# Unread full-width products beside the first tile's score products in a second attention

### Which function is being tuned?

```python
def _L1_xattn_ref(q, k, v, gamma):
    h = 8
    qh = q.reshape(B, h, dq, Lq)      # B = 32, dq = 8, Lq = 256
    kh = k.reshape(B, h, dq, Lk)
    vh = v.reshape(B, h, dv, Lk)
    qk = jnp.einsum('bhdq,bhdl->bhql', qh, kh) * scale
    sm = jax.nn.softmax(qk, axis=-1)
    ret = jnp.einsum('bhql,bhdl->bhdq', sm, vh)
    return gamma * ret.reshape(B, Dv, Lq)
...
x = x + jnp.tanh(g_xattn[1]) * _L1_xattn_ref(_layernorm(x, axis=-1), ctx_2048, ctx_2048, L1_xattn_gamma)
```

### What does the change do?

In the step in which tile 0's scores are made, and in no other, each of the 16 units is preceded by two products of 128x128 weights and 512 columns of `kop[0]`. They write the PSUM buffers of the transposed scores, which hold nothing yet; nothing reads the result, and the first real product into a buffer starts a new sum. The score products and their waits are as before.

```diff
         LAG = 3
+        FILL = 2
         FIRST = Step(0, 0, 1)
...
+                def keep_going(u):
+
+                    for c in range(FILL):
+                        pe.matmul(st_ps[u % 2][:], lhsT=kop[0][:, c % 2, 0:P], rhs=kop[0][:, 0:2].rearrange("p g n -> p (g n)"),
+                                  start=True, stop=True)
+
                 for u in range(UNITS):
                     j, k = divmod(u, 2)
...
                         elif k == 0:
                             after(pe, smax_ready, v.plus(-1), PAIRS, PAIRS - 1 + j)
+                        if v.known and v.n == 0:
+                            keep_going(u)
                         for q in range(2):
                             mm = pe.matmul(s_ps[j % 2][:, k, q * D:(q + 1) * D], lhsT=qop[v.slot][0:MROW, u // 4, u % 4, q * P:(q + 1) * P],
                                            rhs=kop[v.slot][0:MROW, u // 4], start=True, stop=True)
```

### What does the profiler show before the change?

The page is one execution under the profiler, slowest core; times in us unless marked ns, Lnnn a source line. Parts: engine busy times, 40 slices in busy tenths (PEclk is TensorE's granted clock), DMA queues, the critical chain, the costliest instruction groups (busy, mean ns, idle before and its releaser), DMA issues. The chain is left out here.

```text
span 783.5 us, 16203 instructions
## 1 busy us (share of the span) xinstructions
PE 640.9 (82%) x4878; PEld 501.4 (64%) x4878; DVE 498.7 (64%) x858; ACT 420.8 (54%) x852; POOL 285.9 (36%) x383
## 2 busy tenths in 40 slices
PE   4788879999997699999999999977985269999200
PEld 3677757898886566666666666636874159999200
DVE  3878867788878767887788877843661124444123
ACT  3888843443445287778778777773630104555100
POOL 3455561322245734333444344222037400000375
PEclk9999969999998799999999999996997569999755
DMA  4444472000002433343333334100012222433254
GB/s 143 122 114 134 121 252 90 1 1 0 0 22 56 140 111 100 111 108 99 93 113 105 102 90 119 43 3 0 1 41 103 72 67 82 125 123 106 79 153 129
DMA packets 67998, 68.02 MB, mean 87 GB/s; under 512 B 10356, under 2 KB 64212, under 8 KB 67956
## 3 DMA queue, kind: packets, MB, share of 16 engines
q1 hardware_dynamic: 62724, 53.19, 23.3%
q0 software_dynamic: 5232, 14.29, 5.9%
HBM read 37.43 MB, written 29.75 MB: 86 GB/s over the span
## 5 line engine op out<-in xcount | busy, mean ns | idle before, releaser
L1347 DVE TENSOR_REDUCE a_smax<-a_s 128x4 f32<-128x1024 f32 x128 | 154.5, 1209 | 47.7 <-PE a_s L1281 47.4
L1181 ACT ACTIVATE a_prob<-a_st 128x512 f32<-128x512 f32 x256 | 144.4, 591 | 35.1 <-PE a_st L1269 33.9
L1269 PE MATMUL a_st<-qop,kop 128*128 128x256 f32 x512 | 120.7, 318 | 1.0 <-ACT a_prob L1181 0.8
L1269 PEld LDWEIGHTS a_st<-qop,kop 128*128 128x128 f32 x512 | 77.2, 189 | 60.3 <-ACT a_prob L1181 44.6
L1281 PE MATMUL a_s<-kop,qop 127*128 127x256 f32 x512 | 104.7, 290 | 5.6 <-DVE a_smax L1347 3.3
L1281 PEld LDWEIGHTS a_s<-kop,qop 127*128 127x128 f32 x512 | 80.8, 196 | 7.1 <-DVE a_smax L1347 4.0
L1238 PE MATMUL a_pv<-a_prob,a_vt 128*32 128x256 f32 x1024 | 81.6, 391 | 0.7 <-ACT a_pv_sb L1166 0.7
L805 POOL TENSOR_TENSOR f_hs_lo<-f_kept,f_hs_hi 128x512 fp32r<-128x512 f32 x32 | 41.3, 1322 | 85.9 <-ACT f_hs_hi L755 85.9
L1908 POOL DMA_INDIRECT qop<-expert_rows,r_slot x16 | 16.0, 1001 | 103.4 <-issue 103.4
L122 PE MATMUL f_bank<-f_xt_hi,w_hi 128*128 128x512 f32 x128 | 51.6, 403 | 1.2 <-DVE w_raw L847 0.6
L123 PE MATMUL f_bank<-f_xt_lo,w_hi 128*128 128x512 f32 x128 | 51.0, 398 | 0.0
(11 more groups left out here) (253 smaller groups left out, 1649.5 us busy)
## 6 DMA issues: line engine op xcount, KB each, us to landing
kop<-kop_rows SPq DMA_DIRECT2D x128, 48.0 KB
qop<-qop_rows SPq DMA_DIRECT2D x128, 48.0 KB
sorted_rows<-x_all SPq DMA_DIRECT2D x1, 5120.0 KB, 17.4
e_xs<-sorted_rows SPq DMA_DIRECT2D x40, 128.0 KB, 2.2
expert_rows<-e_y SPq DMA_DIRECT2D x40, 128.0 KB, 1.8
kop_rows<-k_hi SPq DMA_DIRECT2D x32, 128.0 KB, 2.3
qop_rows<-q_hi POOLq DMA_DIRECT2D x30, 128.0 KB, 2.5
x_all<-in_x SPq DMA_DIRECT2D x4, 512.0 KB, 5.3
```

The costliest lines, as they stand in the source:

```text
L1181: act.activation(prob[:, u % 8], st_ps[u % 2][:], ACT.Exp, scale=SCALE1).then_inc(prob_ready, 1)
L1269: mm = pe.matmul(st_ps[u % 2][:, c * D:(c + 1) * D], lhsT=kop[t.slot][:, u // 4, c * P:(c + 1) * P], rhs=qop[t.slot][:, u // 4, u % 4], st ...
L1347: dve.tensor_reduce(smax[:, v.slot, 2 * j:2 * j + 2].rearrange("p u q -> p (u q)"), s_ps[j % 2][:].rearrange("p u (q n) -> p (u q) n", q=2 ...
```

### How long did it take before?

| | us |
|---|---|
| median of 3 executions (779.19 to 781.78) | 781.7 |
| the profiled execution's own time | 785.19 |
| its span in the profile | 783.5 |
| TensorE busy, share of the span | 640.9, 82% |
| VectorE busy | 498.7, 64% |
| ScalarE busy | 420.8, 54% |
| GpSimd busy | 285.9, 36% |
| score products of all 16 tiles, busy | 104.7 |
| transposed score products, busy | 120.7 |
| reductions of the scores on VectorE, busy | 154.5 |

### What was expected?

VectorE's reductions were taken to set the step's pace, so fillers save little; one to three pairs at the lower clock add 1 to 3 us, partly absorbed by ScalarE waits, 1 us net: 782.7 us, range 780.0 to 786.0.

### Faster or slower?

The edit hardly moved the run time (+0.38%).

The changed kernel took 785.08 us (median of 35 executions, 782.28 to 786.35) against 782.15 us before (35 executions, 777.43 to 786.58): a ratio of 1.0038, 95% interval 1.0026 to 1.0050, or 2.9 us. On another chip it was 785.13 against 781.89 us, 1.0036 (1.0018 to 1.0055).

A forecast was written before the change was run, and what follows sets the result against it.

The forecast's parts named there:

- 1 us was forecast: Second attention, tile 0's step: one to three pairs at the lower clock add 1 to 3 us, partly absorbed; 1 us net.
- VectorE sets the pace of this step: Second attention's first step, kernel before: VectorE does eight reductions of 1.2 us nearly end to end from 263.40.
- a full clock can therefore win next to nothing: Same step: fillers can only win the gaps of 0.2 us between reductions, under 1 us in all.
- the eight products ahead of the wait are free: Eight fillers fall before TensorE's wait for the first reduction, idle from 261.6 to 264.7, and cost nothing.
- the clock would fall and come back sooner: Tile 0's step: the clock falls again after the idle time; denser work brings it back 3 to 6 us sooner.
- The price of a pair at the full clock: Behind the wait: 4 x 0.1 + 4 x 0.2 = 1.2 us per pair of units, the reduction's own pace.
- one to three pairs were expected at the lower clock: Behind the wait: one to three pairs at 2.4 us each add 1 to 3 us.
- six pairs of 1.2 us from 264.6: Full-clock case behind the wait: six pairs end near 272.2, and the saving is at most 0.5 us.
- six pairs at 2.4 in place of 1.3 us: Strongest slower case: clock low through all of the step, 6 us, 788 us; slower by over 0.5% given 0.13.
- the waits for ScalarE in the next step: Step after tile 0's: these waits absorb some of the added 1 to 3 us, leaving 1 us net.

### Why the time rose by 2.9 us where 1 us was forecast

**The main cause, as far as it is shown.** The 24 unread products (fillers) that stand behind TensorE's wait for the first reduction take TensorE's time in a step in which VectorE sets the pace, and make TensorE the slower of the two. A pair of units takes TensorE 1.42 us with them, at the full clock, and VectorE's reduction of the pair 1.23 us. The next step began 13.7 us after TensorE's restart, against 12.2 us. Of this 1.5 us, 1.3 us reached the restart of TensorE in the next stage, and some 0.7 us more went there to a lower clock that lasted longer (below, read from the traces): together the 2.0 us by which the first indirect store of the sorted rows came late, in both traces of the change. With only the eight fillers ahead of the wait the kernel took 781.58 us against 783.07 us (ratio 0.9986), no slower than before. With the 24 alone it took 788.6 us against 782.63 us (1.0069), in part perhaps by a stall of VectorE of 3.1 us that stands in that run's trace and not in those of the change. With all 32 at half the width it took 782.69 us (0.9992), so their number is not what costs.

**That this delay is the 2.9 us at the end is not shown.** Two runs speak against taking the one for the other. With the fillers of half the width the next step began as late as with the change, 13.7 us after the restart, and the kernel was not slower (0.9992, 0.9967 to 1.0017; three of its twelve executions took 788 to 790 us). Seven products as a bare delay of 1.5 us in a later step put the first store 2.2 us late, and the kernel took 783.23 us against 783.07 us (0.9997, 0.9976 to 1.0018). That interval lies below the change's 1.0026 to 1.0050, and just touches that of its second comparison, 1.0018 to 1.0055.

**What was right.** The forecast said that VectorE sets the pace of this step in the kernel before, that a full clock can therefore win next to nothing, that the eight products ahead of the wait are free, and that the clock would fall and come back sooner. All four were seen. The clock rose at 265.5 us in place of 272, and no time was won by it. In the run with only the first eight it rose at 263.3, and TensorE idled. The time lay in the forecast range, but 2.9 us is nearly three times the 1 us that was summed up, and the terms behind it did not hold.

**The step that failed: two terms of the sum were mis-sized, in opposite directions.** The price of a pair at the full clock was given as 1.2 us, equal to the reduction, from 22 products in 2 us. Those two microseconds are from the alternating stage, where part of the products use 32 columns of the array each and start closer together: eight of them in 0.57 us, 0.07 us each (TensorE in the kernel before):

```profile
277.25 0.64 PE L1238 MATMUL a_pv<-a_prob,a_vt 128*32 128x256 f32 x8
277.82 0.51 PE L1269 MATMUL a_st<-qop,kop 128*128 128x256 f32 x2
```

Starts of whole products lie 0.12 us (256 columns) and 0.235 us (512) apart, and the pair is 1.42 us. Over six pairs that is 6 x 0.19 = 1.1 us more than the reductions take. The other way, one to three pairs were expected at the lower clock, 1 to 3 us; only the first 0.5 us behind the wait ran at it, and the first unit there took 1.05 us in place of 0.71, 0.3 us more. Behind the wait the step took TensorE 9.5 us: six pairs of 1.42 us and 1.0 us of other things, among them this 0.3 us and 0.3 us for four transposes that before ran while VectorE was busy. Before it was 8.0 us: six reductions and 0.6 us between them. That the step's 1.5 us came out near the forecast is luck. Two sums of the forecast are also off as they stand: six pairs of 1.2 us from 264.6 end at 271.8, not 272.2, and six pairs at 2.4 in place of 1.3 us are 6.6 us, not 6.

**Next to nothing was absorbed.** The forecast took part of the loss back from the waits for ScalarE in the next step. From the start of that step to the first transpose behind the attention it was 252.1 us before and 252.0 us with the change; the 1.5 us went through the stage whole, and 1.3 us of it stood at the restart in the feed-forward.

**What was not foreseen: the clock of the next stage.** The forecast had no term for it. The feed-forward restarts TensorE after 8.6 to 8.8 us of idling, at the lower clock. That clock lasted 7.1 and 7.2 us in the two traces of before and 9.2 us in both of the change. In ten traces its length goes with the time from that restart to the first indirect store: 43.0 us where it lasted 6.2 us, 43.6 and 43.7 at 7.1 and 7.2, 44.4 at 9.2. So some 0.7 us more were lost there, and the first store came 2.0 us late. In these traces the length of the lower clock changes with the moment of the restart and does not grow with the delay. With all fillers at half the width the restart came 275.1 us after that in the attention, with the change at 275.5 us; across these 0.4 us the lower clock went from 6.2 to 9.2 us. A bare delay of seven products, 1.5 us, gave 9.0 us of it and a first store 2.2 us late; fifteen products, twice the delay, gave 6.6 us and 2.4 us late. The Trainium skill, in "TensorE: Matmul & The Clock Gate", section "What's actually happening", says that the chip judges TensorE's activity in a free-running window, which does not start anew with a kernel, so that the rise depends on where in it the first product lands. The traces agree in kind: a restart 0.4 us later met 3.0 us more of the lower clock, and the longer bare delay, whose restart was 1.3 us later than that of the shorter, met 2.4 us less. They do not agree in size: the page puts the variation at 500 ns either way. No run changed this clock alone, so its price is read from the traces, not isolated.

**What stays open.** 2.0 of the 2.9 us are in the traces up to the first store. The rest lies behind it or in the spread, and was not settled. The spans of the two traced executions of before were 783.5 and 782.3 us, against 784.3 and 783.4 us with the change, only 0.8 and 1.1 us less; but both traced executions of before were slower than the median of their kernel (785.19 and 784.06 us by the clock that gives 782.15 and 782.08), by more than those of the change (786.10 and 785.20 us, medians 785.08 and 785.13). More than half of the executions before were quicker than any with the change, and none of these was traced; what made them quick, and what the change does to it, is not known. The stretch from the first store to the last output's issue ranged from 198.1 to 202.6 us over all traces, and the two bare delays, as late at the first store as the change, were not slower at the end by more than their intervals (0.9976 to 1.0018, 0.9995 to 1.0044).

### What carries over to other kernels?

Work that is meant to keep TensorE's clock up must fit into the time in which TensorE would wait: ahead of the wait it was free here, behind it the group it belongs to has to stay under the pace of the engine that bounds the step. Ask first whether the clock bounds the step at all; here ten of twelve microseconds ran at the lower clock, and having more of them at the full one won nothing. And take the price of a product from the starts of products of the same shape on the whole array, not from a count over a stretch that mixes shapes. Last, follow a delay to the end before you book it as time: a milestone that is 2 us late need not be 2 us at the end.

### What did the runs show of the hardware that was not expected?

- A restart 0.4 us later came with 3.0 us more of the lower clock, and one 1.6 us later still with 2.6 us less: 6.2, 9.2 and 6.6 us of it, with the restart 275.1, 275.5 and 277.1 us after the one in the attention. The two traces of one kernel agree within 0.1 us, before and after the change.
- The clock can be won and lost within one step. With the first eight fillers alone it was at 1.00 from 263.3 to 266.7 and then at 0.50 again until 270.1, after a stretch in which TensorE was busy for 0.95 of 2 us.
- In two kernels with fillers one VectorE instruction of 0.17 us took 4.11 and 3.11 us. Both times it ended, within 0.05 us, with a GpSimd instruction of 3.15 and 3.19 us that ran beside it; that it was held by this one is likely, and no run tested it.
- During the 32 indirect stores (40 us) ScalarE and VectorE stand still for long stretches that the profile puts down to "remote": in the two traces of the kernel before 27.8 and 35.7 us of ScalarE, and 11.5 and 23.1 us ahead of the VectorE instruction that writes `r_hid`, so they differ from execution to execution of one kernel. What holds them is not known.
